# The mixture-of-experts stage with its rows sorted by expert, 23 tiles, and both layers' weights fetched per tile

## The edit

The two phases after the first attention become one, ordered by a list scheduler (`Plan`, which the phase before already used). The gate results give each (token, chosen expert) pair a row in a buffer in DRAM sorted by expert, each expert's rows padded to whole tiles of 128. With 2,048 pairs and 8 experts, 23 tiles hold any draw. GpSimd scatters the normed tokens into that buffer with 16 indirect transfers of 128 rows, SyncE reads it back in four loads. For each tile SyncE reads the expert's number from a register value and fetches both layers' weights and the first bias (128 x 1,028 float32) into one of four buffers; TensorE turns the tile, multiplies by both layers; the tile of results goes to DRAM. After the last tile GpSimd gathers two rows for each token, 16 indirect transfers, and VectorE adds them with their weights. The linear attention keeps its arithmetic, but its scores now use two banks and two row groups, its state product is split by head, and the casts of its splits move to ScalarE. Every phase end also resets the DMA state of the added semaphores, and the set-up zeroes the sorted buffer once.

```diff
+NS = 2 * T // 128 + E - 1
...
+    c["numbers"] = np.concatenate([128.0 * np.arange(E), np.arange(NS), (np.arange(E)[None, :] <= np.arange(E)[:, None]).ravel()]).astype(np.float32)
...
+        xg_dram = nc.dram_tensor("xg_dram", (NS * 128, D), F32, kind="Internal").ap()
+        y_dram = nc.dram_tensor("y_dram", (NS * 128, D), F32, kind="Internal").ap()
...
+            nc.gpsimd.dma_reset(range(xg_out.num, y_arrived[-1].num + 1))
+            nc.gpsimd.sem_clear(range(xg_out.num, y_arrived[-1].num + 1))
...
-                layer_norm(block, x_tok, xs_tok, both, "ln1")
...
-                w_e1 = sb("w_e1", [128, E, EH], F32, tmp)
-                w_e2 = sb("w_e2", [128, E, 4, D], F32, tmp)
...
+            NW = 4
...
+                w_exp = sb("w_exp", [128, NW, 2 * EH + 4], F32, second)
...
+                NY = 3
...
-                    places += [(u, "up", u), (u + 2.1, "down", u)]
...
+                for s in range(NS):
+                    t = 22.0 + 2.2 * s
+                    at.update({("turn_x", s): t, ("up", s): t + 1.0, ("gelu", s): t + 2.0, ("fetch", s): t - 8.0, ("down", s): t + 4.0, ("keep_y", s): t + 5.0})
...
+                plan2 = Plan((0, 1, 2, 3, 5, 6, 7))
...
+                for q in range(2 * NT):
+                    add("POOL", "scatter", q, 1.1, [("DVE", "kinds", 0)], landing=2.5)
+                for c, (s0, s1) in enumerate(LOADS):
+                    add("SP", "load", c, 0.1, [("POOL", "scatter", 2 * NT - 1)], landing=2.5)
+                for s in range(NS):
+                    add("PE", "turn_x", s, 0.2, [("SP", "load", s // 6)], uses=("gx",))
+                    add("DVE", "turn_x", s, 0.25, [("PE", "turn_x", s), s >= 2 and ("PE", "up", s - 2)], frees=("gx",))
+                    add("SP", "fetch", s, 0.1, [("DVE", "kinds", 0), s >= NW and ("PE", "down", s - NW)], landing=4.0)
+                    add("PE", "up", s, 0.95, [("DVE", "turn_x", s), ("SP", "fetch", s)], uses=("ue",))
+                    add("ACT", "gelu", s, 1.2, [("PE", "up", s), s >= 2 and ("PE", "down", s - 2)], frees=("ue",))
+                    add("PE", "down", s, 0.95, [("ACT", "gelu", s)], uses=("de",))
+                    add("ACT", "keep_y", s, 0.25, [("PE", "down", s), s >= NY and ("SP", "keep_y", s - NY)], frees=("de",))
+                    add("SP", "keep_y", s, 0.1, [("ACT", "keep_y", s)], landing=2.4)
...
+                for q in range(2 * NT):
+                    add("POOL", "gather", q, 1.1, [("SP", "keep_y", NS - 1), ("ACT", "split", 7)], landing=2.5)
+                for i in range(NT):
+                    add("DVE", "combine", i, 0.8, [("POOL", "gather", 2 * i + 1)])
...
+                        def place(k):
+                            pe.wait_ge(S("chosen"), 2)
+                            free_bank("pf", 0)
+                            pe.matmul(bank("pf", 0, 0, E * (NT + 1)), earlier[:], chosen[:].rearrange("p i e -> p (i e)"), start=True, stop=False, skip_group_check=True)
+                            for i in range(NT):
+                                last = pe.matmul(bank("pf", 0, E * (i + 1), E * (NT + 1)), all_ones[:],
+                                                 chosen[:, i, :].unsqueeze(1).to_broadcast([128, NT - i, E]), start=False, stop=(i == NT - 1), skip_group_check=True)
+                            last.then_inc(S("places"), 1)
...
-                        def up(u):
-                            n, k = divmod(u, 4)
-                            e, j = jobs[n]
-                            for c, (e0, _) in enumerate(EXPERT_LOADS):
-                                if (e, j, k) == (e0, 0, 0):
-                                    pe.wait_ge(S(f"experts_in{c}"), 32)
-                            if u >= 2:
-                                pe.wait_ge(S("e_gelu"), u - 1)
-                            pe.matmul(PS[:, u % 2, :], w_e1[:, e, 128 * k:128 * k + 128], xT[:, 512 * j:512 * j + 512], start=True, stop=True).then_inc(S("e_up"), 1)
...
-                            for i in range(4):
-                                last = pe.matmul(PS[:, DOWN_BANK[n % 2], 128 * i:128 * i + 128], hid[:, u % NH, 128 * i:128 * i + 128], w_e2[:, e, k, :],
-                                                 start=(k == 0 and i == 0), stop=(k == 3), skip_group_check=True)
-                            last.then_inc(S("e_down"), 1)
...
-                                pe.matmul(PS[:, 5, 128 * g:128 * g + 128], KV[:, i % 2, GH * g:GH * g + GH, :].rearrange("p h s -> p (h s)"),
-                                          r_q[:, 128 * i:128 * i + 128], start=True, stop=False, skip_group_check=True)
...
+                                if i:
+                                    pe.matmul(out_k, KV[:, i % 2, GH * g + k, :], r_q[:, 128 * i:128 * i + 128], start=True, stop=False, skip_group_check=True)
...
+                        def turn_x(s):
+                            pe.wait_ge(S(f"xg_in{s // 6}"), 16)
+                            turn("gx", s, [xg[:, s, :]], "xg_turned")
+
+                        def up(s):
+                            pe.wait_ge(S(f"w_exp_in{s % NW}"), 16 * (s // NW + 1))
+                            pe.wait_ge(S("xgT"), s + 1)
+                            free_bank("ue", s)
+                            for c in range(4):
+                                last = pe.matmul(bank("ue", s, 128 * c, 128 * c + 128), w_exp[:, s % NW, 128 * c:128 * c + 128], xgT[:, s % 2, :], start=True, stop=True)
+                            last.then_inc(S("e_up"), 1)
+
+                        def down(s):
+                            pe.wait_ge(S("e_gelu"), 4 * s + 4)
+                            free_bank("de", s)
+                            for c in range(4):
+                                last = pe.matmul(bank("de", s, 0, D), h_exp[:, s % 2, c, :], w_exp[:, s % NW, EH + 4 + 128 * c:EH + 4 + 128 * c + 128], start=(c == 0), stop=(c == 3))
+                            last.then_inc(S("e_down"), 1)
...
-                            act.dma_start(w_e1[:, e0:e1], a["w_e1"][:, e0:e1]).then_inc(S(f"experts_in{c}"), 16)
-                            act.dma_start(w_e2[:, e0:e1], a["w_e2"][:, e0:e1]).then_inc(S(f"experts_in{c}"), 16)
...
+                        def slots_of(k):
+                            small = [128, E, E]
+                            dve.wait_ge(S("places"), 1)
+                            counts = bank("pf", 0, E * NT, E * NT + E)
+                            link(dve.tensor_tensor(gt[:, 0], counts.unsqueeze(2).to_broadcast(small), steps_of_128.unsqueeze(1).to_broadcast(small), ALU.is_gt))
+                            link(dve.reduce_sum(tiles_of[:], gt[:, 0], AX.X))
+                            link(dve.tensor_tensor(gt[:, 0], tiles_of[:].unsqueeze(1).to_broadcast(small), no_later, ALU.mult))
+                            link(dve.reduce_sum(upto[:], gt[:, 0], AX.X))
+                            link(dve.tensor_tensor(base[:], upto[:], tiles_of[:], ALU.subtract))
+                            link(dve.tensor_scalar(base[:], base[:], 128.0, None, ALU.mult))
+                            dve.tensor_tensor(slot[:], bank("pf", 0, 0, E * NT).rearrange("p (i e) -> p i e", i=NT),
+                                              base[:].unsqueeze(1).to_broadcast([128, NT, E]), ALU.add).then_inc(S("slots_read"), 1)
+                            dve.wait_ge(S("slots_read"), 1)
+
+                        def kinds_of(k):
+                            both = [128, 2, NT, E]
+                            work = gt[:, 0:2].rearrange("p a e f -> p a (e f)").rearrange("p a (i e) -> p a i e", i=NT)
+                            link(dve.tensor_tensor(work, kinds[:], slot[:].unsqueeze(1).to_broadcast(both), ALU.mult))
+                            link(dve.reduce_sum(slots[:], work, AX.X))
+                            dve.tensor_copy(slot_ids[:], slots[:]).then_inc(S("slot_ids"), 1)
+                            tiles = eq[:].rearrange("p i e f -> p (i e f)")[:, 0:NS * E].rearrange("p (s e) -> p s e", s=NS)
+                            link(dve.tensor_tensor(tiles, upto[:].unsqueeze(1).to_broadcast([128, NS, E]), tile_numbers.unsqueeze(2).to_broadcast([128, NS, E]), ALU.is_le))
+                            link(dve.reduce_sum(owner[:], tiles, AX.X))
+                            dve.tensor_scalar(owner_ids[:], owner[:], float(E - 1), None, ALU.min).then_inc(S("owner_ids"), 1)
+                            dve.wait_ge(S("gw"), 1)
+                            link(dve.tensor_tensor(work, kinds[:], gw[:].unsqueeze(1).to_broadcast(both), ALU.mult))
+                            link(dve.reduce_sum(gk[:], work, AX.X))
...
-                        def add_expert(u):
-                            n = u // 4
-                            e, j = jobs[n]
-                            dve.wait_ge(S("e_down"), u + 1)
-                            before_adding("down", u)
-                            for k in range(4):
-                                i = 4 * j + k
```

(185 more changed lines are left out.)

520 lines of the change are left out of this document (282 added, 238 removed).

## What the kernel has to compute

```python
xn = layernorm(x)
x = x + attention0(xn) + ffn0(xn)          # not changed
xn = layernorm(x)
x = x + linear_attention(xn) + moe(xn)
# moe: E = 8 experts, hidden 512, each token uses 2 of them
gates = xf @ gate_w.T + gate_b
weights, indices = top_k(gates, 2)
weights = softmax(weights)
for e in range(8):
    w_e = sum(weights * (indices == e), axis=-1, keepdims=True)
    out = out + w_e * (gelu(xf @ w1[e] + b1[e]) @ w2[e] + b2[e])
```

## Where the time went without the edit

| | before |
|---|---|
| median of 3 runs | 2462.43 us (2457.98 to 2466.43) |
| the profiled execution, timed | 2466.9 us |
| its span in the profile | 2465.2 us |
| TensorE busy | 2050.2 us (83%) |
| VectorE busy | 1461.0 us (59%) |
| ScalarE busy | 1030.6 us (42%) |
| GpSimd busy | 584.9 us (24%) |
| mean granted TensorE clock | 0.914 of full speed |
| read from / written to HBM | 54.22 MB / 15.07 MB |

### Profiler output for the unedited kernel

How to read it: one execution, slowest core, us unless ns; L and a number is a source line. 1 busy time by engine, 2 the same in 40 slices (tenths; PEclk the granted TensorE clock), 3 DMA queues, 4 the chain that set the end, 5 groups by cost and what they waited for, 6 DMA issues and landing times. The chain is left out here.

```text
span 2465.2 us, 47255 instructions
## 1 busy us (share of the span) xinstructions
PE 2050.2 (83%) x18364; PEld 1243.2 (50%) x18428; DVE 1461.0 (59%) x2823; ACT 1030.6 (42%) x1548; POOL 584.9 (24%) x572
## 2 busy tenths in 40 slices
PE   3888986899588898689958888868995888896898
PEld 1544543577254454357735444435772544453676
DVE  4867773633586777363358677726336866763532
ACT  2355544233335554423334555542333455453332
POOL 1434330100242433010024333311002433322000
PEclk9899999899789998889978989888997899998899
DMA  4300000310220000041022000003102100002210
GB/s 140 59 4 4 3 4 14 120 27 1 56 43 4 4 4 2 14 120 27 1 57 42 4 4 4 2 25 109 27 1 67 32 4 4 4 2 71 62 26 10
DMA packets 82389, 74.58 MB, mean 30 GB/s; under 512 B 18136, under 2 KB 77144, under 8 KB 80728
## 3 DMA queue, kind: packets, MB, share of 16 engines
q1 hardware_dynamic: 78704, 54.64, 10.0%
q10 hardware_dynamic: 3456, 16.78, 1.8%
HBM read 54.22 MB, written 15.07 MB: 28 GB/s over the span
## 5 line engine op out<-in xcount | busy, mean ns | idle before, releaser
L945 ACT ACTIVATE P<-PS 128x1024 f32<-128x1024 f32 (+3 forms) x384 | 306.5, 811 | 330.8 <-PE PS L632 165.7
L801 DVE TENSOR_REDUCE mx<-PS 128x2 f32<-128x1024 f32 (+3 forms) x384 | 362.0, 952 | 79.7 <-PE PS L611 42.9
L1431 ACT ACTIVATE hid_e<-PS,b_e 128x512 f32<-128x512 f32 x256 | 175.5, 687 | 385.9 <-PE PS L1308 385.9
L1318 PEld LDWEIGHTS PS<-w_e,hid_e 128*128 128x128 f32 x2048 | 270.0, 195 | 107.7 <-issue 104.7
L1308 PE MATMUL PS<-xT,w_e 128*128 128x512 f32 x512 | 277.4, 625 | 0.0
L1318 PE MATMUL PS<-w_e,hid_e 128*128 128x128 f32 x2048 | 274.9, 279 | 0.0
L673 PE MATMUL PS<-w_qkv,hT 128*128 128x512 f32 x384 | 208.6, 643 | 2.7 <-ACT V_A L974 2.7
L1067 POOL TENSOR_TENSOR nrm<-nrm,minus_half 128x16 f32<-128x16 f32 x64 | 194.1, 3033 | 5.3
L650 PE MATMUL PS<-P,Vst 128*9 128x512 f32 (+3 forms) x1536 | 169.0, 513 | 24.8 <-ACT P L945 23.8
L290 POOL TENSOR_TENSOR rstd<-var_eps,minus_half 128x8 f32<-128x8 f32 x8 | 13.1, 1636 | 735.7 <-DVE var_eps L284 735.7
L632 PE MATMUL PS<-Qs,Ks 51*128 51x512 bf16 (+3 forms) x768 | 132.5, 346 | 54.9 <-DVE mx L801 39.0
(11 more groups left out here) (193 smaller groups left out, 3850.4 us busy)
## 6 DMA issues: line engine op xcount, KB each, us to landing
parts_dram<-parts SPq DMA_DIRECT2D x96, 128.0 KB, 2.4
w_e<-in_w_e ACTq DMA_DIRECT2D x8, 1024.0 KB, 10.9
w_e<-in_w_e ACTq DMA_DIRECT2D x8, 768.0 KB, 7.1
Ks<-parts_dram SPq DMA_DIRECT2D x96, 64.0 KB
Ks<-parts_dram SPq DMA_DIRECT2D x96, 48.0 KB
Qs<-parts_dram SPq DMA_DIRECT2D x16, 192.0 KB
Qs<-parts_dram SPq DMA_DIRECT2D x16, 144.0 KB
x_tok<-in_x SPq DMA_DIRECT2D x4, 512.0 KB, 4.4
```

The source lines that it names most:

```text
L801: dve.reduce_max(mx[:, G % 2, 2 * p:2 * p + 2, i % 4, lo // 512], two_banks(("ma", "mb"), m, hi - lo), AX.X).then_inc(S("max_read"), 1)
L945: act.activation(P[:, n % NP, :, 0:hi - lo], two_banks(("ka", "kb"), n, hi - lo), ACT.Exp, scale=1.0 / math.sqrt(DH)).then_inc(S("exp"), 1)
L1318: last = pe.matmul(PS[:, DOWN_BANK[n % 2], 128 * i:128 * i + 128], hid[:, u % NH, 128 * i:128 * i + 128], w_e2[:, e, k, :], start=(k == 0 ...
L1431: act.activation(hid[:, k % NH, :], PS[:, k % 2, :], ACT.Gelu, bias=b_e1[:, jobs[k // 4][0], k % 4:k % 4 + 1]).then_inc(S("e_gelu"), 1)
```

## Measured

Change in run time: -1.6%.

The changed kernel takes 2422.0 us (median of 4 runs, 2419.03 to 2430.41) against 2463.77 us before in the same comparison; the ratio is 0.984 with a 95% interval of 0.981 to 0.987. So it is faster by 41.8 us, where 109 us were forecast. The profiled execution's span is 2417.6 us, and the mean granted clock of TensorE went from 0.914 to 0.876 of full speed. HBM reads went from 54.22 to 96.18 MB.

The account below looks back on a forecast made before the run. TensorE was taken to bound the changed stage: 25 + 30 + about 95 + 22, some 172 us a pass in place of 200. Four passes save about 110 us, giving 2355 us, range 2270 to 2450 us.

Parts of the forecast that it names:

- TensorE bounds the stage: Second norm to pass end: TensorE sets the time, and some 65 us of its work a pass is gone.
- What is left of TensorE's work runs dense: Middle of the changed stage: the remaining TensorE work, tiles and linear attention, takes about 95 us a pass without gaps.
- The head: Before the first tile: 25 us of norm and gates, then places, slots, scatters and read back, 30 in the sum.
- The tail: After the last tile: 16 gathers one after another, last sum and store, about 25 us, 22 in the sum.
- Four buffers hide 12 MB of weights a pass: Weight fetches in the tiles: 0.53 MB a tile needs about 150 GB/s over 80 us, so four buffers should hide them.
- The way to the other side: Indirect transfers hold GpSimd some 3 us, SyncE delays fetches; both pass ends grow 30 us, about 2510 us; slower 0.14.

## Looking back

### Why the size was wrong

The time fell, and it lay in the range of 2270 to 2450 us, but 41.8 us came where 109 were forecast. The main cause is the order in which the engines' lists hold the work. In a better order of the same instructions, made by letting the scheduler count transfers as overlapping, the kernel took 2363.4 us. That is 58.6 us less than the 2422.0 of the changed kernel, and 8 us from the forecast of 2355. That closeness is partly luck, as the errors of the terms in the last column below offset one another. The stage before also took 202.5 to 205.9 us a pass, where the forecast took it as 200.

For the changed stage, from the second norm to the end of a pass, the forecast was 172 us; the first pass took 193.9, the others 189 to 192:

| part of the stage | forecast, us | changed kernel, us | better order, us |
|---|---|---|---|
| start to the first tile | 55 | 81 | 62 |
| first tile to the last | 95 | 79 | 83 |
| tail | 22 | 33.5 | 32.4 |

**TensorE bounds the stage, and some 65 us of its work a pass go.** Right for the work. TensorE's busy time fell from 2050.2 to 1774.0 us, 69 us a pass. What the changes inside the linear attention did to that was not measured apart. But TensorE no longer sets the time alone: its idle time in the stage, first pass, rose from 20.6 to 79.7 us. The lower mean clock is not the cause of the loss: it was 0.876 here and 0.874 in the better order.

**What is left of TensorE's work runs dense.** This is the step that failed. While the tiles ran, TensorE worked 64.8 us of 80. Its list had a tile's up products just ahead of the same tile's down products, and 13 times in 23 tiles it waited about 1 us for ScalarE's gelu between them (13.4 us). When only the weight fetches were counted as overlapping, the scheduler put the next tile's up products ahead of this tile's down products. The stretch then took 65 us, TensorE was busy 62.1 of it, and the kernel took 2364.8 us, 57 us less. The Trainium skill, page "Perfetto Trace Analysis", section "Optimization Strategy", says that the same gap repeating on the engine that should be saturated can mean too few buffers for the next tile; here the gap repeats, but it went with the number of buffers and banks unchanged, so that the order was its cause.

**The head: gates, sort and read back give the first tile at 55 us.** Mis-sized by 26 us. The prediction's text puts the chain at 25 us beyond the gates, its sum at 30. Gates and slots took 25 us and the 16 scatters 21 us, near the forecast. What was missed is that the read back stood in SyncE's list behind 72 restacking transfers of the attention, which held it for some 27 us. TensorE did 25 us of attention in that time, so not all of it was lost. When only the scatters were counted as overlapping, which moved the read back and the tiles forward, the first tile came at 56.5 us and the kernel took 2381.5 us, 40.5 us less. The two moves do not add up: in the better order, where TensorE is busy 81.8 of 83 us, an earlier first tile only changes places with the attention.

Both losses come from one line of the scheduler, which counted the landing of each transfer before the next of its kind. By its sums the scatters took 16 x 3.63 = 58 us, against 21 measured, and the fetches came 4.1 us apart. So it put the tiles late and no closer together than such fetches. The forecast took the interleaving for granted, though the diff has these durations.

**The tail: 22 us (in the prediction's text about 25).** Mis-sized; it took 33.5 us, from 592.6 to 626.1 us, where the kernel before had 7 us without TensorE. The last tile's store took 2.6 us, the way from the first to the last gather 18.8, landing and sum 3.3, and the output with the end of the phase 8.8. With 8 of the 16 gathers left out the kernel took 2379.5 us, 42.5 us less, so the gathers lie wholly on the path. In the better order this error was offset by a shorter middle, 83 us in place of 95.

**Four buffers hide 12 MB of weights a pass.** Right, but for small waits. With 19 of 23 fetches left out the kernel took 2423.5 us, the same; and in the order with 65 us for the tiles 188 GB/s were moved, with 2.2 us of waiting for weights.

**The way to the other side: some 3 us of GpSimd for each indirect transfer.** It did not happen. One holds GpSimd for 0.95 us and they follow at 1.25. What it said of in-order SyncE came about for the read back, not for the fetches: TensorE waited 0.7 us for weights in the whole run. The price named there does not follow from its own terms either: 30 us more at both ends of four passes are 240 us on top of 2355, about 2595 and not 2510.

**Not forecast.** The set-up, which now also zeroes the sorted buffer, grew by 6 us (the first sequence's load starts at 30.52 us, before at 24.55); how much of it is the zeroing was not measured. And TensorE, with little to do, was granted 0.51 of its clock between 457 and 481 us, close to the lower level of 1.2 of 2.4 GHz. It was idle for 16.4 of those 24 us.

### What to carry to other kernels

When a change removes work from the bounding engine, do not carry its old density over: with a third of the work gone, what separates two dependent steps in its list (here up products and down products of one tile) becomes a wait, and the order has to be looked at anew. A scheduler's durations decide that order; transfers in flight together must not be added one after another. A read that waits for another engine should not stand in a queue behind work that it has nothing to do with, and gathers that can only start after the last tile are paid in full.

### What the runs showed of the hardware

- Indirect transfers of 128 rows of 512 bytes cost GpSimd 0.95 us each and follow one another at 1.25 us, while each lands 2.5 us after its issue in the gathers and 3.7 us in the scatters (medians). The page "DMA: Bandwidth & Descriptors" of the Trainium skill, section "Anatomy of one DMA — SWDGE (gpsimd) path", gives a fit of 2.0 us plus bytes at 436 GB/s; for 64 KB that would be an estimate of 2.15 us, below the 2.5 and 3.7 measured. The next transfer does not wait for the landing.
- The fetch whose address comes from a register took SyncE's queue 0.34 us, like the other transfers in that queue, and 0.53 MB landed in 3.6 us; with more of them in flight, 4.5 us.
- In the changed kernel's order, where TensorE waits for the gelu, 28 or 151 GB/s of traffic made little difference to the tiles' time: 78 us against 80.
